# A first expert tile's rows ahead of two weight splits, and a batch's memory scores moved from the last attention step into two expert tiles

**Profiler page.** How to read it: one execution, slowest core, us unless ns; L and a number is a source line. 1 busy time by engine, 2 the same in 40 slices (tenths; PEclk the granted TensorE clock), 3 DMA queues, 4 the chain that set the end, 5 groups by cost and what they waited for, 6 DMA issues and landing times. The chain is left out here.

```text
span 974.1 us, 26323 instructions
## 1 busy us (share of the span) xinstructions
PE 888.2 (91%) x7836; PEld 660.1 (68%) x7837; DVE 733.4 (75%) x2705; ACT 587.0 (60%) x1356; POOL 422.6 (43%) x410
## 2 busy tenths in 40 slices
PE   4799999998999999999999599999999899999960
PEld 2255766656666576575666388898888788988840
DVE  5738899996898988999998788665567765555574
ACT  4147466573565654746557588765677566666653
POOL 8228056464553745547447314322223523322323
PEclk8789999998999999999999799999999999999995
DMA  6894212525024242250315342332223333322374
GB/s 191 253 228 126 67 46 78 120 67 134 25 77 122 67 114 41 67 133 1 114 64 166 138 131 46 51 50 46 45 45 72 84 46 54 50 48 45 49 234 146
DMA packets 60501, 89.72 MB, mean 92 GB/s; under 512 B 8796, under 2 KB 49904, under 8 KB 59344
## 3 DMA queue, kind: packets, MB, share of 16 engines
q1 hardware_dynamic: 44772, 60.74, 22.3%
q0 software_dynamic: 13728, 21.90, 12.1%
q10 hardware_dynamic: 1876, 5.51, 1.7%
HBM read 52.53 MB, written 35.47 MB: 90 GB/s over the span
## 5 line engine op out<-in xcount | busy, mean ns | idle before, releaser
L2093 DVE CUSTOM_DVE_ANT_0 junk<-sm,mask_ts 128x512 bf16<-128x512 f32 (+3 forms) x512 | 221.1, 484 | 20.9 <-PE sm L1452 19.7
L1170 ACT ACTIVATE arena_b<-st 128x512 f32<-128x512 f32 x320 | 180.7, 596 | 83.1 <-PE st L1414 80.2
L1012 POOL DMA_INDIRECT sums<-arena_b x64 | 108.6, 1696 | 259.5 <-DVE arena_b L2317 249.5
L2279 DVE TENSOR_TENSOR arena_b<-arena_b 128x256 f16<-128x256 f32 (+1 forms) x280 | 111.7, 411 | 92.2 <-ACT arena_b L1252 89.3
L1412 PE MATMUL st<-arena_a 128*128 128x384 f16 (+3 forms) x512 | 127.2, 302 | 7.6 <-issue 4.5
L1615 PE MATMUL st<-arena_b,arena_a 128*128 128x256 f16 (+1 forms) x840 | 112.1, 270 | 14.0 <-DVE arena_b L1973 12.3
L1452 PE MATMUL sm<-arena_a 128*128 128x512 f16 (+3 forms) x512 | 117.0, 309 | 4.0 <-DVE maxes L2093 3.1
L1628 PE MATMUL pv<-arena_a,arena_b 128*128 x816 | 111.6, 273 | 0.0
L1615 PE MATMUL sm<-arena_b,arena_a 128*128 128x256 f16 (+1 forms) x840 | 111.3, 269 | 0.0
L1628 PE MATMUL sm<-arena_a,arena_b 128*128 x792 | 108.8, 273 | 0.0
L1248 ACT ACTIVATE arena_b<-sm,arena_b 128x256 f32<-128x256 f32 (+1 forms) x140 | 65.3, 466 | 63.2 <-PE sm L1615 48.8
(11 more groups left out here) (388 smaller groups left out, 1703.5 us busy)
## 6 DMA issues: line engine op xcount, KB each, us to landing
arena_b<-slots SPq DMA_DIRECT2D x32, 260.0 KB, 2.8
arena_a<-w SPq DMA_DIRECT2D x8, 1024.0 KB, 7.1
arena_b<-x_tr SPq DMA_DIRECT2D x8, 512.0 KB, 3.8
q_rows<-arena_b SPq DMA_DIRECT2D x32, 128.0 KB
k_rows<-arena_b SPq DMA_DIRECT2D x32, 128.0 KB
res<-x_tok POOLq DMA_DIRECT2D x8, 512.0 KB, 6.4
sums<-res SPq DMA_DIRECT2D x8, 512.0 KB, 3.4
arena_a<-q_rows SPq DMA_DIRECT2D x30, 128.0 KB
```

What stands on the lines that cost most here:

```text
L1012: pool.indirect_dma_start(sums, bass.IndirectOffsetOnAxis(ap=token_now[:, 1 - par, m:m + 1], axis=0), y_out[1 - par][:, m, :], None, compu ...
L1170: act.activation(probs[:, q, :], st_ps[piece % 2][:, :], ACT.Exp, scale=SCORE_SCALE).then_inc(exp_done, 1)
L2093: last = dve.tensor_tensor_reduce(junk[:, n % 3, at:at + width], sm_ps[n % 3][:, at:at + width], mask_ts[:, T - width:T], 1.0, NEG, ALU.ad ...
L2279: dve.tensor_tensor(g_lo[par][:, hc, 0:rows], g_32[:, hc % 4, 0:rows], g_hi[par][:, hc, 0:rows], ALU.subtract).then_inc(hid_done, 1)
```

**Starting point.**

- median of 3 runs: 983.36 us (975.73 to 985.7)
- profiled execution, its own time: 976.08 us
- span of the profiled execution: 974.1 us
- TensorE matmul busy: 888.2 us, 91% of the span
- VectorE busy: 733.4 us, 75%
- ScalarE busy: 587.0 us, 60%
- GpSimd busy: 422.6 us, 43%

**Reference program.**

```python
rd_M = jnp.einsum('bhti,bhtij->bhtj', rd, M_all)
score_M = jnp.sum(rd_M * rd, axis=-1)
score_M2 = jnp.sum(rd_M * rd_M, axis=-1)
alpha = jax.nn.sigmoid(iter_mix)
mem_score = (1 - alpha) * score_M + alpha * score_M2
...
gated = jax.nn.sigmoid(mem_score_t * mem_scale) * gate
gated = jnp.mean(gated, axis=-1, keepdims=True)
return (seq_out + gated * mem_val) @ out_w.T + out_b
...
logits = xf @ wr + br
topk_vals, topk_idx = jax.lax.top_k(logits, K)
gates = jax.nn.softmax(topk_vals, axis=-1)
h = jax.nn.gelu(jnp.einsum('nd,edh->enh', xf, w1) + b1[:, None, :], approximate=False)
y = jnp.einsum('enh,ehd->end', h, w2) + b2[:, None, :]
```

**Modification.** In the last attention step every engine leaves out the memory scores and takes the first expert tile's rows ahead of weight splits 2 and 3. The last batch's scores become two pieces: four instructions at the first point of tile 5 and five at its second point. The exponential behind them moves from the second point of tile 5 to the first point of tile 6, and weight split 15 from the first point of tile 5 to the second of tile 4.

```diff
-        (4, 0): [("weights", 12), ("weights", 13)], (4, 1): [("weights", 14)],
-        (5, 0): [("weights", 15)], (5, 1): [("last_memory_gates", 0)],
-        (6, 0): [("o_tokens", 0)], (6, 1): [("o_tokens", 1)],
+        (4, 0): [("weights", 12), ("weights", 13)], (4, 1): [("weights", 14), ("weights", 15)],
+        (5, 0): [("last_memory_scores", 0)], (5, 1): [("last_memory_scores", 1)],
+        (6, 0): [("last_memory_gates", 0), ("o_tokens", 0)], (6, 1): [("o_tokens", 1)],
...
+        last_stages = [s for s in stages if s[0] != "memory_scores"]
+        last_stages.remove(("first_rows", 0))
+        last_stages.insert(last_stages.index(("first_weights", 2)), ("first_rows", 0))
...
-            for stage, n in first_stages if at == 0 else stages:
+            for stage, n in first_stages if at == 0 else last_stages if at == B else stages:
...
-                def memory_scores(b):
-                    links = [0]
+                def memory_scores(b, first=True, second=True):
+                    links = [0 if first else 4]
...
+                    if first:
+                        dve.wait_ge(dve_chain_m, n_of(NM * (b + 1)))
+                        s_chain(dve.tensor_tensor(rp, rdm[:, :, :], lines[:, 1, :, ::-1], ALU.mult))
+                        s_wait()
+                        s_chain(dve.tensor_reduce(s12[:, 0, :], rp, AX.X, ALU.add))
+                        s_wait()
+                        s_chain(dve.tensor_tensor(rp, rdm[:, :, :], rdm[:, :, :], ALU.mult))
+                        s_wait()
+                        s_chain(dve.tensor_reduce(s12[:, 1, :], rp, AX.X, ALU.add))
+                    if not second:
+                        return
+                    if not first:
+                        s_wait()
                     s_chain(dve.tensor_scalar(s12[:, 0, :], s12[:, 0, :], alpha[:, 0:1], None, ALU.mult))
...
-                            "o_tokens": o_out, "z": z, "last_gates": lambda _: gates(i - 2), "early_table": early_table, "late_table": late_table}
+                            "o_tokens": o_out, "z": z, "last_gates": lambda _: gates(i - 2), "last_memory_scores": lambda n: memory_scores(i - 2, n == 0, n == 1), "early_table": early_table, "late_table": late_table}
```

**After the run.** Change in run time: -0.58%.

The changed kernel takes 974.63 us in the median of 18 runs (968.23 to 979.5), the kernel before, timed beside it, 979.3 us in the median of 18 (973.37 to 985.7). The ratio is 0.9942, 95% interval 0.9921 to 0.9963: 5.7 us faster, between 3.6 and 7.7 (the two medians alone differ by 4.7 us, within that interval). Single executions of either kernel lie more than 1% apart, and the two profiled ones (976.08 us before, 975.35 us after) differ by only 0.7 us. Their traces show where the time moved; how much it is worth is read from the ratio.

What follows compares the result with a forecast made beforehand. TensorE was taken to bound the kernel at the change: 7.2 us from the shorter pause, perhaps another microsecond from the clock, less 0.5 us in tile 5, about 7.5 us in all; 975.5 us predicted, range 967 to 982.

Steps and rivals of the forecast that it cites:

- that order: Before the first expert tile: the first product needs all four splits, so their order matters less than the scores' removal.
- the gain at 7.5 us: Whole kernel: the earlier first product should last to the end of the tiles, about 7.5 us in all.
- shrink by 7.2 us: TensorE's pause before the first expert tile: first product at 542 instead of 549.25 us, 7.2 us gained.
- the two splits behind the rows: VectorE before the first expert tile: low rows done at about 539.0 us, splits followed until about 541.7.
- two odd VectorE instructions: In the last batch's scores: odd stalls make some 4.7 of 8.6 us; without them the pieces cost 2.3 and 1.3 us.
- up to another microsecond: First tile's first twelve matmuls, 2.74 us at the lower clock: a shorter pause may return another microsecond.
- The way to the slower side: Stalls again in tiles 5 and 6 delay the next rows, another hits the earlier splits; gain gone, 984 us.
- TensorE is busy to the end of the tiles: Expert tiles: TensorE has no slack there, so the earlier start should last; about 7.5 us in all.
- The scores' price in tile 5: Tile 5: scores on a VectorE two thirds busy, exponential's table loads moved ahead of the next rows; 0.5 us taken off.

**Why the prediction was right on the time and off in its terms.**

**The cause.** Before the first expert tile TensorE stood idle for 11.65 us behind VectorE, which worked through 8.6 us of the last batch's memory scores, then two weight splits, then the tile's rows. With the scores out of that queue the pause was 5.56 us. Moving the scores alone gave a ratio of 0.9941, the whole change 0.9942; taking the rows first alone gave 1.000, with a pause of 11.76 us. So the scores' move is the whole gain that the time shows, and the rows' place none; the forecast, too, had put that order behind the scores' removal. It put the gain at 7.5 us; 5.7 us was measured (3.6 to 7.7). That the forecast time of 975.5 us lies within a microsecond of the measured 974.63 is partly luck: it was taken from a median of 983.36 us in three runs, and the median of 18 was 979.3, so a start that was 4 us too high and a gain that was too large cancelled.

**The pause was mis-sized.** It was to shrink by 7.2 us, and shrank by 6.1. The forecast took the two splits behind the rows at their old length; they took 3.68 us instead of 2.35. They ran against GpSimd's additions for the experts' base rows, which in the kernel before had run beside the scores. GpSimd's timeline there:

```profile
537.78 2.35 POOL L915 TENSOR_TENSOR arena_b<-arena_b 128x1024 f32<-128x1024 f32 x1
540.21 2.91 POOL L918 TENSOR_TENSOR arena_b<-arena_b 128x256 f32<-128x256 f32 x3
543.20 2.34 POOL L920 TENSOR_TENSOR arena_b<-arena_b 128x1024 f32<-128x1024 f32 x1
```

The forecast had noted two odd VectorE instructions, 3.05 us against a usual 0.553 from 537.50, and 2.38 us from 543.24, and had not asked what ran beside them: the first ended 0.4 us after GpSimd's addition of 537.78 to 540.13, the second 0.1 us after that of 543.20 to 545.54. With the additions put behind the splits, the splits took 2.36 us and the pause was 4.25 us, 7.4 us less than before the change and near the 7.2 forecast; the kernel's ratio stayed at 0.9943, as the additions then held up a VectorE instruction of the first tile. The Trainium skill, SBUF — State Buffer, section "Who interferes with whom", says that a VectorE instruction with two SBUF inputs and a GpSimd instruction that reads SBUF share a port, which one of them holds for its whole length; the trace agrees, with 3.05 us against 0.553 for the same instruction.

**The clock gave nothing back in the profiled pair.** A shorter pause was to return up to another microsecond. The first twelve products took 2.74 us after either pause, and the next twelve 2.12 us before and 2.76 after. The granted clock was 0.50 from 541.41 to 546.50 us, the lower of the two levels (1.2 of 2.4 GHz), after a pause of only 5.56 us. In the four other traces with the scores moved or left out the second twelve took 1.76 to 2.11 us, in the two others with the scores in their old place 2.68 and 2.77 us. So a part of the microsecond may come back in other executions; with single traces that vary this much it is not settled. From the last transposes to tile 1's first product the three traces with the scores in the attention step show 20.4, 21.1 and 21.1 us, four with the scores out of it 15.2, 14.5, 14.3 and 14.0 us: 6.3 us less in the mean, near the 5.7 us measured. (A fifth, with GpSimd's additions put later, shows 13.6 us.)

**The way to the slower side came half true, but not from the scores.** The forecast held that TensorE is busy to the end of the tiles, so that the shift lasts, and feared stalls in tiles 5 and 6 that would hold up the next tile's rows. In the profiled pair the lead did not last: the transposes of tile 1's rows came 7.2 us earlier, those of tile 7's 0.2 us. The stalls came in tiles 3 and 4: GpSimd's scatter-add of a tile's results took 5.37 us and 5.36 us, where most take 1.57, beside VectorE instructions without a gap that read two operands from SBUF. Each ended 1.5 us after VectorE began the low part of the next tile's rows, the first instruction there that takes an operand from PSUM. The landing came late, VectorE waited 4.85 us for it, the next rows were loaded late, and TensorE waited 3.70 us. From 594.32 us, behind that pause, it was granted 0.60 of the clock in the mean of 4.3 us. In the two profiled executions this ate nearly all of the gain. But it seems to belong to both kernels: when four splits took one operand from PSUM (these weights' low halves then come out wrong), at the same 2.35 us for two, the changed kernel went from 0.9942 to 0.9896 and the kernel before from 1.000 to 0.9953, 4.5 and 4.6 us, and no scatter-add in tiles 3 and 4 took more than 2.76 us in either trace. In the changed kernel the row waits from 530 to 700 us fell with it, from 6.3 to 1.2 us. For the kernel before this path is argued, not shown: its own profile has no scatter-add over 2.76 us and row waits of only 1.3 us there, but with the rows taken first and the scores left in the attention step the trace showed a scatter-add of 5.36 us and 4.5 us of row waits. As both kernels gained about as much, what the one pair of profiles shows as given back is not to be read as the price of moving the scores.

The same section of the Trainium skill says that `tensor_tensor` was not seen to stall DMA, and infers as the reason that it takes only the read side of the shared ports while descriptor generation needs the write side. Here scatter-adds, which read their row numbers from SBUF, were held: the second of a tile took 2.41 us beside splits with two SBUF operands and 1.56 us beside splits of equal length that read PSUM, and with these PSUM splits in place the first of the tile still took 2.76 us beside four `tensor_tensor` instructions with two SBUF operands. The measurement decides.

**The scores' price in tile 5** was put at 0.5 us. Without their arithmetic the ratio was 0.9932, 1.0 us less, within the intervals; the scatter-add beside them in tile 5 took 2.75 us instead of 3.22. Open, then; it is not the 4.5 us of the scatter-adds, which were as long without the scores.

**What stays open:** which share of the 4.5 us is the hold-up itself and which the lost gaps in VectorE's run, why some executions have the gap and others not, and whether the kernel before pays its 4.6 us through the same scatter-adds.

**What to carry to other kernels.**

Work that stands in an engine's queue ahead of the one instruction that another engine waits for can cost up to its full length (here 8.6 us stood in the queue and the pause lost 6.1), so move it behind, and look for what will end the wait next: here the splits ended it, and reordering them with the rows gained nothing. An instruction that is several times longer than its like may have a neighbour on another engine that holds it up, as here; look for it before you count on the time coming back, since it may hold up whatever takes the empty place. Compare single profiles only where the executions differ by less than the effect, and let a run with one part alone say whose loss it is.

**What was not expected of the hardware.**

GpSimd's scatter-adds, of 1.57 us as a rule, took 5.36 or 5.37 us beside VectorE instructions with two SBUF operands and no gap between them. There are six such in five traces, and each ended 1.51 or 1.52 us after VectorE began the first instruction that took an operand from PSUM. Where VectorE had a gap of 0.25 us ahead of its splits, one took 2.76 us and ended 1.43 us after the gap began. So it looks as if a scatter-add needs only one opening to get in; no run here tests that alone. Taking one operand of four splits from PSUM left them at 2.35 us for two and took about 4.5 us off the kernel. GpSimd's additions stretched two splits from 2.35 to 3.68 us and were stretched themselves, three of them from 2.91 to 4.05 us:

```profile
538.46 4.05 POOL L921 TENSOR_TENSOR arena_b<-arena_b 128x256 f32<-128x256 f32 x3
```
